# Running gate sums on VectorE instead of TensorE, with PSUM banks, orders and identity matmuls changed around them

### Which function is being tuned?

```python
gk = jax.nn.log_sigmoid(x @ gk_w1 @ gk_w2 + gk_b2) / 16.0
q, k, v = x @ Wq, x @ Wk, x @ Wv                 # heads split off, chunks of 64
Bcum = jnp.cumsum(gc, axis=3)                    # inside each chunk
# per chunk, with the state Hst carried from chunk to chunk
qg = qi * jnp.exp(bi) * scale
kg = ki * jnp.exp(-bi)
o  = (qg @ kg.T * causal) @ vi + qg @ Hst
...
o = o / rms(o) * g_norm_w * g * sigmoid(g)       # g = x @ Wg
h = h + o @ Wo
h = h + ffn(layernorm(h))                        # silu(x w1) * (x w3) @ w2, by expert
```

### What was edited?

- The pre-activations of the gate come out with channels on partitions and tokens along the free axis (`gates`: the same two matmuls with operands swapped). The sums over tokens are made by one `tensor_tensor_scan` on VectorE over 2x2 blocks of 130 columns, with a factor tile `keep` that restarts the sum at each chunk. The `cum_w` matmuls are gone. The host hands in the first chunk's tokens in reverse order, so that both chunks count away from the boundary, and turns the output back.
- The gate projection's second half goes into bank 4, that of `z_ps`. In the last pair, outputs, gates and the second values use banks 0, 1, 5, 6 and 7.
- The second residual is written to a tile of its own, `h2`, and its normalisation (`second_normed`, two 128x256 operations) goes from VectorE to GpSimd, which also takes the low part of the first expert's w2 (128x256 a step) from VectorE. The split of `w_o` goes from step 0 to step 1.
- The order in the steps and in the switch changes on every engine. In the switch 9 of 21 identity matmuls are gone, and ScalarE computes the last reciprocal deviation, with two table loads around it.

```diff
-        z_ps = cum_ps = bank[4]
+        z_ps = bank[4]
         v_ps = bank[5]
         lr_ps = lr_in_bank(bank[6])
         lora_ps = wo_ps = bank[7]
-        g_ps = [bank[7], bank[6]]
+        g_ps = [bank[7], bank[4]]
...
         def gate_bank(j, t):
-            return bank[t] if late(j) else g_ps[t]
+            return bank[5 + t] if late(j) else g_ps[t]
+        def o_bank(j, t):
+            return bank[t] if late(j) else o_ps[t]
+        def v_bank(j, t):
+            return bank[7] if late(j) and t else v_ps
...
+            def second_normed(j):
+                need(pool, xt2_done, j)
+                wait_apart(pool, rstd2_done, j + 1, pool_passed)
+                for t in range(2):
+                    last = nc.gpsimd.tensor_scalar(
+                        xn2[:, t, :], h2[:, t, :], mv2[:, t, 0:1], rstd2[:, t:t + 1], ALU.subtract, ALU.mult)
+                last.then_inc(xn2_done, 1)
...
+            def decays(j):
+                act.wait_ge(scan_done, j + 1)
+                need(act, qg_done, j)
+                need(act, kg_done, j)
+                sums = gk[:, :].rearrange("p (b h n) -> p b h n", h=2, n=CHUNK + 1)[:, :, :, 0:CHUNK]
+                factors = e_qk[:, :, :, :].rearrange("p (b h) w n -> p b (h w) n", h=2)
+                nc.scalar.activation(factors[:, :, 1:3, :], sums, ACT.Exp, scale=1.0 / GATE_NORM).then_inc(epos_done, 1)
+                nc.scalar.activation(factors[:, :, 0::3, :], sums, ACT.Exp, scale=-1.0 / GATE_NORM).then_inc(eneg_done, 1)
...
-                if on(fw) and not opened(fw):
-                    table_set(TABLE_LN_EXP)
+                log_sigmoid(fw)
                 if late(fw):
-                    log_sigmoid(fw)
-                if on(bk):
+                    decays(fw)
                     square(bk, 0)
+                    v_copy(fw, 0)
+                    square(bk, 1)
+                    table_set(TABLE_SILU)
+                    v_copy(fw, 1)
+                    x2_high(cc)
+                    return
+                if opened(fw):
+                    v_copy(fw, 0)
+                else:
+                    square(bk, 0)
+                    square(bk, 1)
+                decays(fw)
+                v_copy(fw, 1 if opened(fw) else 0)
+                table_set(TABLE_SILU)
+                silu(fw, 0)
                 if on(cc):
                     x2_high(cc)
-                if on(fw) and not late(fw):
-                    log_sigmoid(fw)
                 if on(bk):
-                    square(bk, 1)
-                if on(fw):
-                    v_copy(fw, 0)
-                if on(bk) and not late(fw):
-                    o_high(bk, 0)
-                if on(fw):
-                    j = fw
-                    act.wait_ge(cum_done, j + 1)
-                    need(act, qg_done, j)
-                    nc.scalar.activation(e_pos[:, :, :].rearrange("p k n -> p (k n)"), cum_ps[:, :], ACT.Exp).then_inc(epos_done, 1)
-                    need(act, kg_done, j)
-                    nc.scalar.activation(e_neg[:, :, :].rearrange("p k n -> p (k n)"), cum_ps[:, :], ACT.Exp, scale=-1.0).then_inc(eneg_done, 1)
-                if late(fw):
                     v_copy(fw, 1)
                     o_high(bk, 0)
-                    table_set(TABLE_SILU)
-                else:
-                    table_set(TABLE_SILU)
-                    silu(fw, 0)
-                    v_copy(fw, 1)
-                    silu(fw, 1)
-                    if on(bk):
-                        o_high(bk, 1)
+                silu(fw, 1)
+                if on(bk):
+                    o_high(bk, 1)
...
             L, M = NP - 1, NP - 2
-            o_high(M, 1)
             square(L, 0)
             square(L, 1)
             silu(L, 0)
+            o_high(M, 0)
             silu(L, 1)
+            o_high(M, 1)
+            table_set(TABLE_LN_EXP)
             o_high(L, 0)
             o_high(L, 1)
+            for t in range(2):
+                act.wait_ge(closing["mv"], t + 1)
+                nc.scalar.activation(log_v[:, t:t + 1], mv[:, t, 1:2], ACT.Ln, bias=eps_sb[:, 0:1]).then_inc(closing["log"], 1)
+                act.wait_ge(closing["log"], t + 1)
+                nc.scalar.activation(rstd[:, t:t + 1], log_v[:, t:t + 1], ACT.Exp, scale=-0.5).then_inc(closing["rstd"], 1)
             x2_high(M)
             for t in range(2):
                 act.wait_ge(closing["xt2"], t + 1)
                 copy(half(x2_view(x2_hi, L), t), half(xt2_src(close_xt2[t]), t)).then_inc(closing["x2hi"], 1)
+            table_set(TABLE_SILU)
...
-                need(dve, cum_done, j)
-                nc.vector.scalar_tensor_tensor(gk[:, :, :].rearrange("p a b -> p (a b)"), z_ps[:, :], 0.0,
-                                               lsig[:, :], ALU.min, ALU.subtract).then_inc(gk_done, 1)
+                need(dve, eneg_done, j)
+                nc.vector.scalar_tensor_tensor(gk[:, :].rearrange("p (b n) -> p b n", n=SCAN)[:, :, 1:1 + S],
+                                               z_ps[:, :].rearrange("p (b n) -> p b n", n=S), 0.0,
+                                               lsig[:, :].rearrange("p (b n) -> p b n", n=S),
+                                               ALU.min, ALU.subtract).then_inc(gk_done, 1)
+            def running_sums(j):
+                dve.wait_ge(consts, 9)
+                wait_apart(dve, gk_done, j + 1, dve_passed)
+                nc.vector.tensor_tensor_scan(gk[:, :], keep[:, :], gk[:, :], 0.0, ALU.mult, ALU.add).then_inc(scan_done, 1)
...
             def second_residual(j):
                 dve.wait_ge(wo_done, j + 1)
-                rows = Hres[:, bass.ds(2 * j, 2), 0:D]
-                nc.vector.tensor_tensor(rows, rows, wo_ps[:, :].rearrange("p (t d) -> p t d", t=2), ALU.add).then_inc(h2_done, 1)
+                need(dve, h2_stored, 2 * 16 * j)
+                need(dve, xn2_done, j)
+                nc.vector.tensor_tensor(h2[:, :, :], Hres[:, bass.ds(2 * j, 2), 0:D],
+                                        wo_ps[:, :].rearrange("p (t d) -> p t d", t=2), ALU.add).then_inc(h2_done, 1)
...
             def gates(j):
                 pe.wait_ge(lrx_dup_done, j + 2)
                 pe.wait_ge(lrx_lo_done, j + 2)
                 need(pe, am_done, 2 * j - 1)
-                for t in range(2):
-                    last = mm(z_ps[:, t * D:(t + 1) * D], lr_x[0:LK, 1, t * S:(t + 1) * S], lr_w[0:LK, 1, :],
+                for m in range(KT):
+                    last = mm(z_ps[:, m * PT:(m + 1) * PT], lr_w[0:LK, 1, m * P:(m + 1) * P], lr_x[0:LK, 1, :],
                               start=True, stop=True)
                 last.then_inc(z_done, 1)
...
             def scores(j):
                 pe.wait_ge(kg_done, j + 1)
-                pe.wait_ge(v_copied, 2 * j + 2)
+                if late(j):
+                    pe.wait_ge(v_copied, 2 * j + 1)
+                else:
+                    pe.wait_ge(v_copied, 2 * j + 2)
...
                     last.then_inc(lrx_done, 1)
+                if on(cc):
+                    output_projection(cc, 1).then_inc(wo_done, 1)
+                if on(fw):
+                    j = fw
+                    if not opened(fw):
+                        gates(fw)
                     need(pe, qg_done, j)
                     for m in range(KT):
                         last = split_mm(q_ps[:, m * PT:(m + 1) * PT], weights(COL_Q + m * P, P), tokens(0, PT))
@@ -1220,45 +1292,28 @@
                     for m in range(KT):
                         last = split_mm(k_ps[:, m * PT:(m + 1) * PT], weights(COL_K + m * P, P), tokens(0, PT))
                     last.then_inc(k_done, 1)
+                if opened(fw):
+                    gates(fw)
                 if on(en):
                     lora()
                 if late(fw):
-                    gates(fw)
+                    values(bk, 0)
+                    v_proj(fw, 0)
+                    values(bk, 1)
+                    return
                 if on(bk):
                     values(bk, 0)
+                    values(bk, 1)
+                v_proj(fw, 0)
+                output_gate(fw, 0)
                 if on(cc):
                     xt2(cc)
-                if on(fw) and not late(fw):
-                    gates(fw)
-                if on(fw):
-                    j = fw
-                    if not on(bk):
-                        v_proj(fw, 0)
-                    if not late(fw):
-                        output_gate(j, 0)
+                v_proj(fw, 1)
                 if on(bk):
-                    values(bk, 1)
-                if on(fw) and on(bk):
-                    v_proj(fw, 0)
-                if on(fw):
-                    j = fw
-                    pe.wait_ge(gk_done, j + 1)
-                    for t in range(2):
-                        for m in range(KT):
-                            last = mm(cum_ps[:, m * PT + t * S:m * PT + (t + 1) * S], gk[:, t, m * P:(m + 1) * P],
```

(158 more changed lines are left out.)

151 lines of the change are left out of this document (68 added, 83 removed).

### Where does the old version spend its time?

One profiled execution on the slowest core, in us unless ns is written; L12 is line 12 of the kernel. 1 busy time (PEld: TensorE's weight loads), 2 busy tenths in 40 slices (PEclk: granted clock), 3 DMA queues, 4 the chain that ended last, 5 costly groups with the idle time before them and its releaser, 6 DMA issues.

```text
span 268.4 us, 6042 instructions
## 1 busy us (share of the span) xinstructions
PE 256.6 (96%) x1996; PEld 238.7 (89%) x1996; DVE 211.9 (79%) x458; ACT 175.2 (65%) x366; POOL 112.8 (42%) x136
## 2 busy tenths in 40 slices
PE   6599999999999999999999999999999999999994
PEld 6486988989989889889899789999999999999993
DVE  4667677887787877877876967589998989999863
ACT  4377565875875785768758551487777677768641
POOL 4423243262462361421603233376565665665500
PEclk9999999999999999999999999999999999999999
DMA  4686742102103012001001002693749394850211
GB/s 126 154 329 206 210 167 43 42 0 42 43 4 61 20 29 54 0 2 39 0 2 39 0 2 63 175 355 119 235 177 319 128 364 124 304 188 11 78 43 39
DMA packets 11530, 29.08 MB, mean 108 GB/s; under 512 B 1392, under 2 KB 6000, under 8 KB 11504
## 3 DMA queue, kind: packets, MB, share of 16 engines
q1 hardware_dynamic: 10736, 26.51, 29.1%
q0 software_dynamic: 768, 2.23, 4.6%
HBM read 24.54 MB, written 4.19 MB: 107 GB/s over the span
## 4 chain that ended last, share of the span: by engine, by line
PE 45%; DVE 3%; ACT 1%; issue 1%; DVEq 0%; POOL 0%; POOLq 0%; ACTq 0%
PE bank L1031 10%; PE bank L1032 10%; PE bank L1033 10%; PE bank L1322 5%; PE bank L1323 4%; PE bank L1325 3%; PE bank L1047 1%; DVE og L775 1%; PE bank L1113 1%; PE bank L1133 1%; PE bank L1084 1%; DVE ss L766 1%; DVE qg L810 0%; PE bank L1072 0%; ACT lsig L541 0%
## 5 line engine op out<-in xcount | busy, mean ns | idle before, releaser
L483 POOL TENSOR_TENSOR e_lo<-raw,e_hi 128x512 fp32r<-128x512 f32 (+1 forms) x42 | 52.9, 1265 | 33.0 <-ACT e_hi L494 32.2
L1031 PE MATMUL bank<-x_hi,e_hi 128*128 128x256 f32 x176 | 49.3, 280 | 0.0
L1032 PE MATMUL bank<-x_lo,e_hi 128*128 128x256 f32 x176 | 49.2, 279 | 0.0
L1033 PE MATMUL bank<-x_hi,e_lo 128*128 128x256 f32 x176 | 49.2, 279 | 0.0
L494 ACT ACTIVATE e_hi<-raw 128x512 fp32r<-128x512 f32 (+2 forms) x96 | 46.9, 494 | 0.1
L494 ACT ACTIVATE o_hi<-og 128x256 fp32r<-128x256 f32 (+1 forms) x48 | 20.1, 418 | 23.3 <-DVE og L1001 23.0
L1009 DVE TENSOR_TENSOR o_lo<-og,o_hi 128x256 fp32r<-128x256 f32 x40 | 29.6, 739 | 5.0 <-ACT o_hi L494 2.9
L1031 PEld LDWEIGHTS bank<-x_hi,e_hi 128*128 128x128 f32 x176 | 33.3, 189 | 0.0
L1033 PEld LDWEIGHTS bank<-x_hi,e_lo 128*128 128x128 f32 x176 | 33.1, 188 | 0.0
L1032 PEld LDWEIGHTS bank<-x_lo,e_hi 128*128 128x128 f32 x176 | 33.0, 188 | 0.0
L980 DVE TENSOR_TENSOR e_lo<-raw,e_hi 128x256 fp32r<-128x256 f32 x42 | 31.2, 743 | 0.0
(11 more groups left out here) (126 smaller groups left out, 682.8 us busy)
## 6 DMA issues: line engine op xcount, KB each, us to landing
raw<-w SPq DMA_DIRECT2D x16, 768.0 KB, 6.1
raw<-w SPq DMA_DIRECT2D x8, 640.0 KB, 5.9
scratch<-Hres SPq DMA_DIRECT2D x16, 128.0 KB
sg<-scratch SPq DMA_DIRECT2D x8, 256.0 KB, 5.0
out<-v_sb SPq DMA_DIRECT2D x8, 256.0 KB, 4.3
raw<-w_attn SPq DMA_DIRECT2D x2, 512.0 KB, 4.9
raw<-w_attn SPq DMA_DIRECT2D x1, 528.0 KB, 3.8
raw<-w_o SPq DMA_DIRECT2D x1, 512.0 KB, 3.7
```

Of the source, the lines that this page charges most:

```text
L483: nc.gpsimd.tensor_tensor(e_lo[:, a:a + n], raw[1 - s][:, a:a + n], e_hi[:, a:a + n].bitcast(f32), ALU.subtract).then_inc(w13_lo_done, 1)
L1031: mm(out, wh, xh, start=k == 0, stop=False)
L1032: mm(out, wh, xl, start=False, stop=False)
L1033: last = mm(out, wl, xh, start=False, stop=k == n - 1)
```

### How long did it take before?

| | before |
|---|---|
| time, median of 3 runs (lowest to highest) | 270.13 us (269.88 to 270.41) |
| time of the profiled execution, and its span | 270.18 us, 268.4 us |
| TensorE busy | 256.6 us (96%) |
| VectorE busy | 211.9 us (79%) |
| ScalarE busy | 175.2 us (65%) |
| GpSimd busy | 112.8 us (42%) |

### What happened to the run time?

Run time went up by 1.2%.

| | before | after |
|---|---|---|
| median (lowest to highest) | 270.27 us (269.88 to 271.60) | 273.29 us (272.60 to 274.80) |
| ratio to before, 95% interval | | 1.0118 (1.0084 to 1.0151) |
| span of the profiled execution | 268.4 us | 271.8 us |
| TensorE busy | 256.6 us | 250.1 us |
| mean granted TensorE clock | 1.00 | 0.984 (0.979 to 0.987 in the four runs) |

The account below looks back on a forecast made before the run. TensorE was taken to bound the kernel where the change acts. From 270.1 us, 8.4 for gate sums and 1.0 in the switch came off, 0.5 for the last step's chain and 0.8 for new waits went on: 262.0 us, between 259.5 and 266.0.

Parts of the forecast that it names:

- What leaves TensorE leaves the time, as long as the other engines keep up: Attention loop: TensorE is the bound, so removing the gate-sum matmuls saves 1.05 us a step, 8.4 us over eight steps.
- new waits: Reordered loop: small new waits of about 0.1 us a step give back 0.8 us.
- GpSimd is busy 7 of 20 us, and VectorE would stand near 85%, so neither becomes the bound: Attention loop: VectorE and GpSimd keep up after work moves between them, VectorE near 85% of a shorter step.
- The exchange between VectorE and GpSimd: Loop: VectorE gains the scan and loses about as much to GpSimd, two normalisation halves and, in six steps, a weight split.
- The scan's price: VectorE in the loop: one 520-column scan, put between 0.7 us and twice that, from 0.68 us for 512 columns.
- The forecast's rival: Every step: VectorE's longer serial chain or GpSimd's late normalisation stops TensorE over 1.2 us; about 272 us; slower 0.07.
- 1.0 of the switch: Switch: removing identity matmuls, two pairs on the chain at 0.45 us each, others mostly covering waits, saves 1.0 us.
- 0.5 back for the bare chain: Last step, gate to scores: about 7 us of chain against some 6 us of matmuls adds 0.5 us.
- its second half: Rival's GpSimd part: late normalisation there stops TensorE by more than 1.2 us in every step, about 272 us.

### Why was the prediction wrong?

The forecast was 262.0 us, between 259.5 and 266.0; the kernel took 273.3. The main cause: **in the loop TensorE stopped being what sets the pace, because GpSimd came late to the head scales.** The second normalisation, moved to GpSimd, stands in its queue ahead of the scales that VectorE needs for the gated products. It took 3.25 us: 2.44 of its own, and 0.8 more because VectorE's new scan of 1.24 us runs beside it. The freed time came back as waits of TensorE: the loop step was 18.60 us before and 18.72 after, instead of 17.55. That took the gain away. With the normalisation cut to 16 of 256 columns the step was 17.83 us and the kernel took 268.5; with the scan cut to 8 of 520 columns 17.87 and 264.5. The kernel got slower than before by the opening and the first two steps, which together lost 4.95 us to new waits, a later start and a lower clock.

- **What leaves TensorE leaves the time, as long as the other engines keep up: this step failed.** The forecast took 1.05 us off each of eight steps, 8.4 us in all, because TensorE was busy for 20.00 and 19.82 of 20 us. The matmuls did go, but over pairs 1 to 6, where 5.25 us had gone, the time rose by 0.69 us. The forecast had allowed 0.1 us a step for new waits; the listed ones alone were 0.8 to 1.0 us.
- **"GpSimd is busy 7 of 20 us, and VectorE would stand near 85%, so neither becomes the bound": the argument by busy share failed.** VectorE was busy for 15.6 to 16 of 20 us before and after, and GpSimd for 10 to 12 after, yet their order of work set the step: normalisation and then head scales on GpSimd, gated products on VectorE, the low part that frees bank 3, and only then the next pair's transposes on TensorE. Over five kernels the step moved one to one with the time at which the second gated products began. Cutting the normalisation alone freed 0.89 us a step, cutting the scan alone 0.85, and both, with the first waits filled, 0.99 (a step of 17.73 us): they free the same waits.
- **The exchange between VectorE and GpSimd was mis-sized.** The forecast called it even. The two operations of 128x256 took 0.73 us on VectorE and 3.25 on GpSimd. Put back on VectorE, which lengthens VectorE's own work, they gave 270.42 us and a step of 18.28. The Trainium skill, "GPSIMD Engine Reference", section 4.1, calls one-input elementwise work on GpSimd roughly line-rate and two-input work about half as fast as on VectorE. Here the one-input operation took 1.21 us on GpSimd when no long scan ran beside it, against 0.41 on VectorE, so the measurement decides.
- **The scan's price was right, what it does beside GpSimd was missed.** It was put between 0.7 and 1.4 us and took 1.24. The Trainium skill, "DVE: opcode table, instruction layouts, handler registers and perf-mode slots", section 6, says that this scan runs at half throughput; 1.24 us for 520 columns beside 0.68 for a product over 512 agree with it. The forecast's rival had it lengthen the chain on VectorE. With the scan cut, the sum of squares on VectorE came only 0.1 us earlier in the step, while GpSimd's unchanged normalisation fell from 3.25 to 2.44 us and the head scales began 0.8 us earlier.
- **The opening and the first two steps were left out.** To the first scores 2.53 us were lost, though 1.05 us of matmuls had gone there. Two fills of 0.49 us each ahead of the identity tile and the first row gather put the first gather 0.6 us later than before; moved further back, they gave 271.15 us. Before the first scores TensorE waited 2.59 us (0.46 before): the scores' bank 4 now also holds the gate's second half, so they wait for its silu, and that stands behind scan, exponentials and a table load. The scan alone is 1.1 us of the wait. A further 1.49 us came before the second step's gate matmuls, which now stand directly behind the low-rank matmuls whose copies they need; in later steps an output projection covers that.
- **The clock was not reckoned with.** After the first of those two waits the granted clock fell to 0.50, the lower of its two levels (1.2 GHz), from 30.8 to 37.6 us, and matmuls of 256 columns started 0.21 us apart instead of 0.115. Eighteen identity matmuls in the two waits, nothing else changed, kept it at 1.00 and gave 270.85 us, 2.4 us less. The Trainium skill, "TensorE: Matmul & The Clock Gate", Part 1, says that an idle TensorE falls to half its clock and that the phase varies between runs. The runs agree on both: with the fills moved, one execution kept a mean clock of 1.000 behind waits of 2.59 and 1.49 us and had a span of 267.3 us, and five of the other nine had 0.981 to 0.987 and 269.7 to 270.1 us.
- **The last step and the switch gained more than forecast.** From the scores of pair 6 to the first expert matmul the kernel gained 2.27 us; the forecast's terms for it (1.05 us of matmuls, 1.0 of the switch, 0.5 back for the bare chain) make 1.55. The wait before the last scores grew only from 0.54 to 0.77 us. How the gain of that part splits between order, banks and identity matmuls wasn't tried.
- **The rival that was named was the right one.** The forecast's strongest way to the other side was VectorE's longer chain or GpSimd's late normalisation stopping TensorE in every step, with about 272 us. It was given a chance of 7 in 100, and its second half is what happened, in the loop at 1.17 us a step (18.72 - 17.55).

What stays open: with both parts cut a wait of 0.2 us for the low part remained, and the step stood 0.18 us above 17.55. The lateness at the first scores isn't split in full. Besides the longer wait there and the later start, ScalarE waited 1.69 us for the second part of the attention weights (the transfers took 6.9 us, median of two, against 4.9 before), and TensorE then waited 0.73 us before its gate matmuls at 19.9 us, which isn't listed in the profiles with the waits filled or the fills moved.

### What carries over to other kernels?

An engine that is 99% busy shows that it is the bound now, not by how much: before taking work from it, walk the ring of dependences that one loop step closes through the other engines, and add what the change puts on it; here 1.05 us less work met as much new latency and the step didn't move. What is handed to a lightly used engine must be judged by its duration there, by what stands behind it in that engine's queue, and by what the other engines run at that moment. When a cut frees time, look in the trace through which engine it did: here shortening a VectorE operation helped by shortening GpSimd's. Where a change makes TensorE wait for some microseconds in a busy kernel, look at the granted clock behind the wait, and price both.

### What did the runs show of the hardware that was not expected?

- VectorE's scan slows GpSimd. The 128x256 normalisation with two per-partition scalars took 1.21 to 1.25 us on GpSimd with the scan cut to 8 columns, and up to 2.25 us when it began near a scan of 520 columns (1.24 us); over 16 columns it took 0.42 to 0.45 us, and up to 1.45 beside the full scan.
- The same normalisation took 0.41 us on VectorE, a third of its time on an undisturbed GpSimd.
- The fall of the clock is not certain: the profile with the fills moved had waits of 2.59 and 1.49 us and stayed at 1.00, that of the changed kernel had the same waits and fell. Between executions of the kernel with the fills moved this was worth 2.4 to 2.8 us of span. One profile would have told either story.
- Identity matmuls pay only where they fit the wait: the same 18 that took 2.4 us off the changed kernel brought TensorE 0.26 us late to the first scores once the scan was cut.
